# A two-layer graph kernel: softmax in two steps instead of three, last sums in pairs

**Profiler page.** One profiled execution on the slowest core, in us unless ns is written; L12 is line 12 of the kernel. 1 busy time (PEld: TensorE's weight loads), 2 busy tenths in 40 slices (PEclk: granted clock), 3 DMA queues, 4 the chain that ended last, 5 costly groups with the idle time before them and its releaser, 6 DMA issues. The chain is left out here.

```text
span 1147.9 us, 21509 instructions
## 1 busy us (share of the span) xinstructions
PE 826.4 (72%) x5377; PEld 673.2 (59%) x5377; DVE 919.5 (80%) x3861; ACT 786.6 (69%) x2095; POOL 767.8 (67%) x810
## 2 busy tenths in 40 slices
PE   3688787878788777877864687776777677667770
PEld 2577776777687767777742355555555455445550
DVE  6778989989989999999876799887778777666650
ACT  2899989989889899999821576654555555555550
POOL 6777766667767676676000777777777777777774
PEclk9999989989989999999975698978887887886665
DMA  5577878888877888888542333432333333232210
GB/s 164 185 265 253 289 250 282 259 275 258 282 252 237 276 264 289 270 291 272 195 147 68 104 121 103 120 94 89 101 101 92 91 101 99 88 87 77 83 53 27
DMA packets 138728, 199.56 MB, mean 174 GB/s; under 512 B 23890, under 2 KB 94679, under 8 KB 138608
## 3 DMA queue, kind: packets, MB, share of 16 engines
q1 hardware_dynamic: 113392, 149.31, 39.6%
q0 software_dynamic: 25216, 48.88, 15.0%
HBM read 110.50 MB, written 90.42 MB: 175 GB/s over the span
## 5 line engine op out<-in xcount | busy, mean ns | idle before, releaser
L632 POOL DMA_INDIRECT x1s<-x_rows,gx x197 | 193.7, 983 | 145.3 <-DVE gx L1414 85.5
L602 POOL DMA_INDIRECT xs<-in_x,gsrc x197 | 187.8, 953 | 103.6 <-issue 50.6
L639 POOL DMA_INDIRECT out_x<-xdst,sidx x197 | 194.6, 988 | 60.0 <-issue 58.8
L608 POOL DMA_INDIRECT xdst<-in_x,gdst x197 | 188.6, 958 | 60.0 <-issue 60.0
L938 ACT ACTIVATE nnorm<-xn,nmr,rstd 128x128 f32<-128x128 f32 x392 | 161.1, 482 | 4.6 <-DVE nmr L1221 4.6
L737 PE MATMUL bank<-src_w,hT 128*128 128x128 f32 x784 | 110.8, 286 | 62.3 <-DVE xn L1262 53.9
L896 PEld LDWEIGHTS bank<-msg,same 128*128 128x128 f32 x394 | 75.2, 226 | 119.2 <-issue 107.5
L737 PEld LDWEIGHTS bank<-src_w,hT 128*128 128x128 f32 x784 | 98.2, 197 | 70.7 <-ACT hT L976 54.2
L896 PE MATMUL bank<-msg,same 128*128 128x128 f32 x394 | 96.3, 332 | 57.1 <-ACT msg L1066 34.2
L976 ACT ACTIVATE hT<-bank 128x512 f32<-128x512 f32 (+1 forms) x198 | 110.4, 580 | 20.6 <-PE bank L691 16.7
L1501 DVE BATCH_NORM_STATS2 stats<-x1s 128x6 f32<-128x128 f32 x197 | 42.9, 279 | 94.4 <-DMA x1s<-x_rows,gx 94.4
(11 more groups left out here) (197 smaller groups left out, 2296.3 us busy)
## 6 DMA issues: line engine op xcount, KB each, us to landing
xn<-in_x SPq DMA_DIRECT2D x49, 512.0 KB
x_rows<-xn SPq DMA_DIRECT2D x49, 512.0 KB
out_x<-xn SPq DMA_DIRECT2D x49, 512.0 KB
edge_attr_transposed<-eaT SPq DMA_DIRECT2D x49, 256.0 KB
drow<-mirrored_dst SPq DMA_DIRECT2D x98, 128.0 KB, 3.4
x_rows<-xdst SPq DMA_DIRECT2D x49, 256.0 KB
eaT<-edge_attr_transposed SPq DMA_DIRECT2D x49, 256.0 KB
eab<-in_edge_attr SPq DMA_DIRECT2D x48, 256.0 KB
```

What stands on the lines that cost most here:

```text
L602: pool.indirect_dma_start(xs[:, b, t, :], None, x, bass.IndirectOffsetOnAxis(gsrc[:, k:k + 1], 0)).then_inc(got_src[b], 16)
L608: pool.indirect_dma_start(xdst[:, k, :], None, x, bass.IndirectOffsetOnAxis(gdst[:, k:k + 1], 0)).then_inc(got_dst[b], 16)
L632: pool.indirect_dma_start(x1s[:, r, t, :], None, x1_rows, bass.IndirectOffsetOnAxis(gx1[:, k:k + 1], 0)).then_inc(got_x1[r], 16)
L639: pool.indirect_dma_start(out, bass.IndirectOffsetOnAxis(sidx[:, k:k + 1], 0), xdst[:, k, :], None, bounds_check=N - 1, oob_is_err=False). ...
```

**Old kernel.**

| what | value |
|---|---|
| median of 3 runs | 1151.4 us (1150.4 to 1154.25) |
| the profiled execution | 1150.03 us, span 1147.9 us |
| busy: TensorE / VectorE / ScalarE / GpSimd | 826.4 / 919.5 / 786.6 / 767.8 us |
| 400 to 500 us: VectorE / ScalarE busy | 96.14 / 93.23 us of 100 |
| 530 to 640 us: GpSimd's gathers of line 632 wait for the row numbers of line 1414 | 85.5 us, once |
| granted TensorE clock, 560 to 575 us, and from 590 to 640 us | 1.00, and 0.50 of full speed |

**Computes.**

```python
# layer 0 on h = relu(layernorm(x)): attention over the edges of a destination
h = x @ w.T;  rh = edge_attr @ w_r.T
e = leaky_relu(s_src[src] + s_dst[dst] + s_rel)
ex = exp(e - segment_max(e, dst)[dst])
alpha = ex / segment_sum(ex, dst)[dst]
agg = segment_sum(alpha[:, None] * (h[src] + rh), dst)
h_out = relu(where(deg > 0, agg + h @ loop_w, h))
# layer 1 on h = relu(layernorm(x + h_out)): filtered messages
W = ssp(ssp(edge_attr @ w1.T + b1) @ w2.T + b2)      # ssp: softplus less log 2
out = segment_sum(h[src] @ fc1_w.T * W, dst)
```

**Change tried.** The four softmax stages are placed in the two steps after a batch instead of three; the sums of a batch begin one step earlier, the last four groups are summed two to a step, and the loop has one step fewer. Twelve groups are indexed in the first half, all at every fourth step, and the second half finds row numbers for five groups at a time. The first row numbers are found in the last step but one. There are six instead of seven buffers for the products and four instead of three for the gathered source rows.

```diff
@@ -20,11 +20,11 @@
 LT = NT + 2 * ET
 HT = 100
 BATCH = 3
-MGS = 7
-INDEXED = 14
-INDEX_BATCH = 6
+MGS = 6
+INDEXED = 12
+INDEX_BATCH = 5
 ACT_DST = 2
-XS = 3
+XS = 4
 LEAD = 8
 RING = 9
 EPS = 1e-5
@@ -72,18 +72,18 @@
     sum_step = {}
     for gs in batches:
         for i, g in enumerate(gs):
-            sum_step[g] = max(gs[-1] + 4 + i, sum_step.get(g - 1, 0) + 1)
+            sum_step[g] = max(gs[-1] + 3 + i, sum_step.get(g - 1, 0) + 1)
     summed_at = {s: (g,) for g, s in sum_step.items() if s <= GE}
     PAIRED = max(g for gs in summed_at.values() for g in gs) + 1
-    assert batches[-1][0] == GE - 2 and PAIRED == GE - 5
-    summed_at.update({GE + 1: (PAIRED, PAIRED + 1), GE + 2: (PAIRED + 2,), GE + 3: (PAIRED + 3, PAIRED + 4)})
+    assert batches[-1][0] == GE - 2 and PAIRED == GE - 4
+    summed_at.update({GE + 1: (PAIRED, PAIRED + 1), GE + 2: (PAIRED + 2, PAIRED + 3)})
     END = max(summed_at) + 2
 
-    index_steps = [2 + 4 * i for i in range(INDEXED - 4)] + [END - 7 + i for i in range(4)]
+    index_steps = [2 + 4 * i for i in range(INDEXED)]
     index_at = {c: g for g, c in enumerate(index_steps)}
     find_batches = [list(range(i, min(i + INDEX_BATCH, GE))) for i in range(INDEXED, GE, INDEX_BATCH)]
     find_at = {gs[-1] - INDEXED + 2: gs for gs in find_batches}
-    assert len(index_at) == INDEXED
+    assert len(index_at) == INDEXED and max(index_at) < GE - 1
 
     def indexed_by(c):
 
@@ -787,21 +787,21 @@
 
             def softmax_mid(c):
 
-                for stage, ago in ((1, 2), (3, 3)):
+                for stage, ago in ((0, 1), (2, 2)):
                     if c - ago in lasts:
                         wait(pe, s_side, indexed_by(c - 1))
                         softmax(lasts[c - ago], stage)
 
             def softmax_late(c):
 
-                for stage, ago in ((0, 1), (2, 2)):
+                for stage, ago in ((1, 1), (3, 2)):
                     if c - ago in lasts:
                         wait(pe, s_side, indexed_by(c))
                         softmax(lasts[c - ago], stage)
 
             def softmax_read(c):
 
-                return max([12 * lasts[c - ago] + n for ago, n in ((2, 6), (3, 12)) if c - ago in lasts], default=0)
+                return max([12 * lasts[c - ago] + n for ago, n in ((1, 3), (2, 7), (3, 12)) if c - ago in lasts], default=0)
 
             lasts = {gs[-1]: b for b, gs in enumerate(batches)}
 
@@ -847,10 +847,10 @@
                 node_half(c, 0)
                 for g in gc[0:1]:
                     sum_tile(g, 3)
+                softmax_late(c)
                 for g in gc[1:]:
                     for j in range(nt(g)):
                         sum_tile(g, j)
-                softmax_late(c)
 
             def turn_x1(g):
                 if g < GE:
@@ -997,8 +997,8 @@
             lasts = {gs[-1]: b for b, gs in enumerate(batches)}
 
             def softmax(c):
-                if c - 3 in lasts:
-                    b = lasts[c - 3]
+                if c - 2 in lasts:
+                    b = lasts[c - 2]
                     R = tiles_to(batches[b][-1] + 1) - tiles_to(batches[b][0])
                     act.wait_ge(s_sd, 12 * b + 11)
                     act.activation(ex[0:R, :], zsum[0:R, :], ACT.Exp).then_inc(s_sa, 1)
@@ -1009,7 +1009,6 @@
             guess_rstd(FIRST + 1, FIRST, s_mom, s_lnv, s_guess, *part(FIRST + 1))
             for c in range(FIRST, END):
                 gc = summed_at.get(c, ())
-                softmax(c)
                 evict(c, 0)
                 evict(c, 1)
                 for g in gc[0:1]:
@@ -1029,6 +1028,7 @@
                 evict(c, 4)
                 for g in gc[0:1]:
                     carry(g, 3)
+                softmax(c)
                 for g in gc[1:]:
                     for j in range(nt(g)):
                         carry(g, j)
@@ -1394,6 +1394,7 @@
 
             def read_counts(lo, hi, psum, at):
 
+                dve.wait_ge(s_tp, LAST_TURN)
                 dve.wait_ge(s_cnt, hi)
                 t0, t1 = tiles_to(lo), tiles_to(hi)
                 index_of_x1(v.tensor_scalar(fin_y[:, 0:t1 - t0], psum[:, at + t0:at + t1], 128.0 - 65536.0, None, ALU.add))
@@ -1467,6 +1468,8 @@
                     finish_x1(g)
                 for g in before[1:]:
                     weights(g)
+                    if c == END - 2:
+                        read_counts(0, INDEXED, CB[0], COUNT0)
                     invert(g)
                     take_shares(g)
                     finish_x1(g)
@@ -1478,20 +1481,17 @@
                 node_stats(c + 2)
                 step_moments(c + 2)
                 mark_side(index_at.get(c))
+                combine(c, 0)
+                softmax_late(c)
                 for g in after:
                     select(g)
-                combine(c, 0)
-                softmax_late(c)
                 if c == 0:
                     step_tables()
                     row_tables()
                     assert ran[0] == 33
-                if c == END - 3:
+                if c == END - 2:
+                    find_x1_rows(0, INDEXED)
                     split_bias()
-                if c == END - 1:
-                    dve.wait_ge(s_tp, LAST_TURN)
-                    read_counts(0, INDEXED, CB[0], COUNT0)
-                    find_x1_rows(0, INDEXED)
 
 
             def x1_stats(g):
```

**Effect.** The kernel now needs 1.2% less time.

| | before | after |
|---|---|---|
| median | 1152.83 us | 1138.45 us |
| ratio of the runs, 95% interval | | 0.988 [0.9844, 0.9917] |
| span of the profiled execution | 1147.9 us | 1136.9 us |
| scores of group 49 on VectorE (step 50) | 588.28 us | 586.35 us |
| last finished layer-0 row starts | 626.11 us | 614.25 us |

What follows compares the result with a forecast made beforehand. GpSimd's issue of gathers and scatters was taken to pace the second half, so an earlier end of the first half counts fully: 20 us less 3.3, less about 1, some 16 us gained, 1136 us, range 1128 to 1146.

Steps and rivals of the forecast that it cites:

- The mechanism: Second half, paced by GpSimd issuing gathers and scatters: ending the first half earlier ends the kernel earlier by the same amount.
- The stretch without edges is 47.5 us and becomes 27: 20 us gained.: End of first half, step 50's first denominators to last finished row: 47.5 us becomes about 27, 20 us gained.
- the walk-through of the new order: End of first half: the new order followed with the same durations gives about 27 us for the stretch.
- What the indexing of the two last groups costs: a wait such as 2.56 us and the marking.: Steps 50 and 51: two indexed groups go, whose marking cost a wait such as 2.56 us and 0.81 us work.
- One more group's sums make the edge steps 3.3 us longer, new waits 1 us.: Edge steps: one more group's sums add 2.2 and 1.1 us on a 96% busy VectorE; new waits about 1 us.
- The fourth gather buffer does nothing.: First half: the fourth gather buffer removes GpSimd waits that nobody feels; no gain counted.
- The packed softmax could stall VectorE in every batch, 24 us.: Softmax: a 1.5 us VectorE stall in each of 16 batches, 24 us, kernel about 1159 us; slower given 0.05.

**Why the prediction was right, and which of its steps were not.**

The forecast was 1136 us, from 16 us gained; 1138.45 us came, 14.4 us below the runs beside it. The mechanism held: the second half is paced by GpSimd's issue of gathers and scatters and moves forward as a whole when the first half ends earlier. In the profiled executions the first gather came 13.07 us earlier and the span was 11.0 us shorter. Where the other 3.4 us of the medians lie is not shown.

The main cause of the outcome is the shorter stretch without edge work at the end of the first half: from the copy of the last edge group's scores (group 49 of 0 to 49, in step 50, the first step of the loop that takes in no edges) to the first gather it took 41.19 us before and 30.05 us after. It has two causes of about one size. With the softmax packing, the earlier sums, one step fewer and the new order within a step alone the stretch took 35.59 us (the kernel 1144.28 us, ratio 0.9929), and 4.83 us of that gain lie behind step 52's first denominators, where one step fewer follows; with only the indexing taken out of the last steps it took 34.26 us (1145.55 us, ratio 0.9946). That is 5.60 and 6.93 us, together 12.5 us where 11.1 were measured; finding the row numbers ahead of the last two groups costs 1.06 us of the difference (28.99 us with them found last, in one trace), which leaves 0.3 us.

Step by step:

- *The stretch without edges is 47.5 us and becomes 27: 20 us gained.* Twice what came. The row that it starts from, at 578.87 us, is of step 49, which still has nodes and edges in flight, not of step 50: the score copy that follows it has eight columns, that of the last group two. From step 50 the stretch was 39.6 us, and became 29.7: 9.9 us. The length of before was 7.9 us, one step, too long, and the walk-through of the new order 2.7 us short of what it took.
- *What the indexing of the two last groups costs: a wait such as 2.56 us and the marking.* Too small a picture. Taking it out was worth 6.93 us of the stretch. 2.7 us of that is shown to be a queue: the counting matmuls, 0.27 us of work at the head of steps 51 and 52, waited 3.76 and 5.37 us for VectorE's weighted sums, because they write a bank that VectorE reads, and all sums stood behind them in TensorE's order. With the two groups' counts in another bank the counts waited no longer and the stretch took 38.51 us (the kernel 1149.65 us against 1152.41 us, ratio 0.9979, interval 0.9954 to 1.0004, so the median alone does not show it). The waits overstate the price: 2.29 us of it came behind step 52's denominators and 0.57 us in the step before, because a sum of step 52 waits 3.03 us for VectorE even with the counts out of its way. Of the other 4.2 us 2.95 lie in step 51, where the distance matmuls stand ahead of the later sums, and 1.08 us in step 50 (0.2 us are the second read of counts in that run); no run took away the distances or the marking alone, so how they share it is open.
- *One more group's sums make the edge steps 3.3 us longer, new waits 1 us.* It did not show. The scores of group 47 came at 569.93 us before and 569.86 us after, those of group 49 1.93 us earlier. But one execution differs from another by more: a kernel with the same order in its edge steps, only the row numbers found last, has the scores of group 49 at 592.80 us, against 586.35 us. TensorE's waits for combined nodes (50 to 530 us) fell from 45.2 to 25.0 us, and are 24.3 to 30.1 us in the four traces that combine ahead of the selections and 45.2 to 52.0 us in the three that do not. The medians point the same way: kernels with the new order gained more than their stretch did (8.8 against 5.6 us with the old indexing, 12.9 against 10.8 us with three gather buffers, 14.4 against 11.1 us for the whole change), those with the old order hardly (7.6 against 6.9 us without the indexing, 2.8 against 2.7 us with the counts elsewhere). That fits edge steps that became some 3 us shorter, where the prediction had them longer; but the intervals of the medians are as wide as that, and no run had the combining alone, so what paid is open.
- *The fourth gather buffer does nothing.* Nothing speaks against it: with three buffers 1140.18 us, ratio 0.9879, against 0.988, though GpSimd waited 52.8 us instead of 35.0 for ScalarE.
- *The packed softmax could stall VectorE in every batch, 24 us.* It did not come about: the scores of group 49 stand at 586.35 to 592.80 us in the four traces with the packed softmax and at 588.28 to 597.73 us in the three without.

So that the total came close was in part luck: two sizes missed in opposite directions. In the profiled pair that is some 9 to 10 us too much for the end of the first half, some 6 us too little for the steps before it (1.93 us gained instead of 4.3 lost), and 2 us longer in the second half; the 1.93 us and the 2 us are no larger than what single executions differ by.

The Trainium skill, "PSUM — Partial Sum Buffer", section "PSUM bank collisions raise a hardware error", says that two engines must not touch one bank in the same partitions at a time, even at different columns. No run here shows a collision; what the traces show is the wait that this kernel puts ahead of its counts to keep clear of one, 3.76 and 5.37 us, and that 2.7 us of the stretch went when the counts had another bank.

**What to carry to other kernels.**

Where engines hand single results to each other, the price of a side task is not its work but what it makes wait behind it: 0.27 us of counting at the head of a step made a chain of sums 2.3 us longer. Nor is the price the length of the wait, which read 5.37 us: 3.03 us of waiting stayed when the counts were out of the way. Give such work a bank of its own (2.7 us here), or better move it to steps that do not end in such a chain (6.9 us here), and read the gain in a run with that part alone. Before a stretch is measured from a trace, fix its first row by something that occurs once, as the copy of the one-tile group here, and find both ends in the same way in both kernels.

**What the runs showed of the hardware that was not expected.**

TensorE's granted clock was 0.50 of full speed from 590 to 605 us in both kernels, in the stretch where it waits for much of the time (9.38 and 8.03 us busy of 15), and 1.00 from 560 to 575 us, where it was busy 13.33 and 13.41 us: the level of 1.2 GHz instead of 2.4 just where the chain of sums is one after another. The time of the edge steps differs between executions in a way that the edits do not explain: the kernel with the counts of the last two groups in another bank has the instructions of the kernel before in its edge steps, and its scores of group 49 came 9.45 us later than in the kernel before, in steps spread over the first half from some 140 us on. Between 50 and 590 us its VectorE waited 14.3 us for loaded node rows, against 5.2 us in the kernel before; whether that is cause or sign was not tried.
